# A residual added by an accumulating transfer instead of by VectorE

## The diff under test

`shift_x` is gone, and `xs` keeps the plain input. VectorE writes product plus shift into `ys`. GpSimd then issues a transfer that reads the same tile of `x` from DRAM a second time and adds it to `ys` in place; SyncE stores the tile when that has landed. `ys` has four buffers instead of two. A load waits only for `centred`, and stands ahead of the store in SyncE's order. The last tile, which was stored in two halves, is now added and stored whole.

```diff
-        ys = sb("ys", [P, 2, T])
+        ys = sb("ys", [P, UNROLL, T])
...
-            def store(b, buf):
-                sp.wait_ge(y_done, b + 1)
+            def store(b, buf, adds):
+                sp.wait_ge(x_added[buf], 16 * adds)
                 sp.dma_start(out[bass.ds(b, 1), :, :].rearrange("b c t -> c (b t)"), ys[:, buf, :])\
                   .then_inc(y_stored[buf], 16)
...
             with sp.Fori(0, B // UNROLL - 1) as g:
                 for u in range(UNROLL):
-                    store(UNROLL * g + u, u % 2)
+                    sp.wait_ge(centred, UNROLL * g + (u + 1))
                     load(UNROLL * g + (u + UNROLL), u)
-            for b in range(B - UNROLL, B - 1):
-                store(b, b % 2)
-
-            for n, o in enumerate((0, HALF)):
-                sp.wait_ge(last_half_y_done, n + 1)
-                sp.dma_start(out[B - 1, :, o:o + HALF], ys[:, 1, o:o + HALF]).then_inc(y_stored[1], 16)
...
+                    store(UNROLL * g + u, u, g + 1)
+            for u in range(UNROLL):
+                store(B - UNROLL + u, u, B // UNROLL)
...
-            def add_x(b, u, stores):
+            def shift_product(b, u, stores):
 
                 dve.wait_ge(big_read, b + 2)
-                dve.wait_ge(shifted, b + 1)
                 if stores is not None:
-                    dve.wait_ge(y_stored[u % 2], 16 * stores)
-                nc.vector.tensor_tensor(ys[:, u % 2, :], scaled[:], xs[:, u % UNROLL, :], ALU.add)\
+                    dve.wait_ge(y_stored[u % UNROLL], 16 * stores)
+                nc.vector.tensor_tensor(ys[:, u % UNROLL, :], scaled[:], out_shift[:], ALU.add)\
                   .then_inc(y_done, 1)
...
-            def shift_x(b, u):
-
-                dve.wait_ge(centred, b + 1)
-                nc.vector.tensor_tensor(xs[:, u % UNROLL, :], xs[:, u % UNROLL, :], out_shift[:],
-                                        ALU.add).then_inc(shifted, 1)
...
             def inverse_deviation(b, par, steady):
 
+                if steady:
+                    pool.wait_ge(big_read, b)
+                    pool.wait_ge(y_done, b)
                 pool.wait_ge(var_eps_done, b + 1)
-                if steady:
-                    pool.wait_ge(big_read, b)
...
+            def add_x(b, buf):
+
+                pool.dma_start(ys[:, buf, :], x[bass.ds(b, 1), :, :].rearrange("b c t -> c (b t)"),
+                               accum_op=ALU.add).then_inc(x_added[buf], 16)
+
+            inverse_deviation(0, 0, False)
+            for b in range(1, UNROLL):
+                inverse_deviation(b, b % 2, True)
+                add_x(b - 1, b - 1)
+            with pool.Fori(1, B // UNROLL) as g:
+                for u in range(UNROLL):
+                    inverse_deviation(UNROLL * g + u, u % 2, True)
+                    add_x(UNROLL * g + (u - 1), (u - 1) % UNROLL)
+            pool.wait_ge(y_done, B)
+            add_x(B - 1, UNROLL - 1)
```

More of the change, by code:

```diff
@@ L105, in adaln_ffn @@
         x_loaded = [sem(f"x_loaded{n}") for n in range(UNROLL)]
-        y_stored = [sem(f"y_stored{n}") for n in range(2)]
+        y_stored = [sem(f"y_stored{n}") for n in range(UNROLL)]
+        x_added = [sem(f"x_added{n}") for n in range(UNROLL)]
         w_loaded = [sem(f"w_loaded{n}") for n in range(K)]
@@ L139, in adaln_ffn @@
         big_read = sem("big_read")
-        shifted = sem("shifted")
         y_done = sem("y_done")
@@ L144, in adaln_ffn @@
         last_half_scaled = sem("last_half_scaled")
-        last_half_y_done = sem("last_half_y_done")
         block = ctx.enter_context(nc.Block())
@@ L174, in _ @@
                 for u in range(UNROLL):
-                    store(UNROLL * g + u, u % 2)
+                    sp.wait_ge(centred, UNROLL * g + (u + 1))
                     load(UNROLL * g + (u + UNROLL), u)
-            for b in range(B - UNROLL, B - 1):
-                store(b, b % 2)
-            for n, o in enumerate((0, HALF)):
-                sp.wait_ge(last_half_y_done, n + 1)
-                sp.dma_start(out[B - 1, :, o:o + HALF], ys[:, 1, o:o + HALF]).then_inc(y_stored[1], 16)
-            sp.wait_ge(y_stored[0], 16 * (B // 2))
-            sp.wait_ge(y_stored[1], 16 * (B // 2 + 1))
+                    store(UNROLL * g + u, u, g + 1)
+            for u in range(UNROLL):
+                store(B - UNROLL + u, u, B // UNROLL)
+            for n in range(UNROLL):
+                sp.wait_ge(y_stored[n], 16 * (B // UNROLL))
         @block.scalar
@@ L482, in window @@
                 take_h(i + 1, u + 1, True)
[L483 to L486, removed]
+                shift_product(i - 1, u - 1, stores)
                 variance(i, u % 2, steady or i >= 2)
-                shift_x(i + 1, u + 1)
                 low_part(i + 1, (u + 1) % 2, True)
                 sum_chunks(i + 1, (u + 1) % 2, True)
-            for i in range(1, UNROLL):
-                window(i, i, (i - 1) // 2 if i >= 3 else None, False)
+            for i in range(1, UNROLL + 1):
+                window(i, i, None, False)
             with dve.Fori(1, B // UNROLL - 1) as g:
-                for u in range(UNROLL):
-                    window(UNROLL * g + u, u, (UNROLL // 2) * g + (u - 1) // 2, True)
-            for u in range(UNROLL):
+                for u in range(1, UNROLL + 1):
+                    window(UNROLL * g + u, u, g, True)
+            for u in range(1, UNROLL):
                 i = B - UNROLL + u
@@ L502, in _ @@
                     take_h(i + 1, u + 1, True)
-                add_x(i - 1, u - 1, (i - 1) // 2)
+                shift_product(i - 1, u - 1, B // UNROLL - 1)
                 variance(i, u % 2, True)
                 if i + 1 < B:
-                    shift_x(i + 1, u + 1)
                     low_part(i + 1, (u + 1) % 2, True)
@@ L510, in _ @@
             dve.wait_ge(rstd_done, B)
-            dve.wait_ge(shifted, B)
-            dve.wait_ge(y_stored[1], 16 * (B // 2 - 1))
+            dve.wait_ge(y_stored[UNROLL - 1], 16 * (B // UNROLL - 1))
             for n, o in enumerate((0, HALF)):
@@ L519, in _ @@
                 dve.wait_ge(last_half_scaled, n + 1)
-                nc.vector.tensor_tensor(ys[:, 1, cols], scaled[:, cols], xs[:, UNROLL - 1, cols],
-                                        ALU.add).then_inc(last_half_y_done, 1)
+                last = nc.vector.tensor_tensor(ys[:, UNROLL - 1, cols], scaled[:, cols],
+                                               out_shift[:, cols], ALU.add)
+            last.then_inc(y_done, 1)
         @block.gpsimd
@@ L536, in inverse_deviation @@
             def inverse_deviation(b, par, steady):
-                pool.wait_ge(var_eps_done, b + 1)
                 if steady:
                     pool.wait_ge(big_read, b)
+                    pool.wait_ge(y_done, b)
+                pool.wait_ge(var_eps_done, b + 1)
                 nc.gpsimd.tensor_tensor(rstd[:, par:par + 1], var_eps[:, par:par + 1], neg_half[:],
                                         ALU.pow).then_inc(rstd_done, 1)
[L544 to L548, removed]
+            def add_x(b, buf):
[11 more added lines that the diff above has]
+            add_x(B - 1, UNROLL - 1)
 _INS = ["x", "itok_B_0_7", "fside_8xS_0", "L0_cond_weights", "L0_ffn_weight", "L0_ffn_gamma",
```

## The program it belongs to

```python
w = weights[subjects]; b = bias[subjects]
h = jnp.einsum('bct,bcd->bdt', x, w) + b[:, :, None]
mean = jnp.mean(h, axis=-1, keepdims=True)
var = jnp.mean(jnp.square(h - mean), axis=-1, keepdims=True)
hn = (h - mean) * jax.lax.rsqrt(var + EPS) * ln_weight + ln_bias
quant_w = jnp.sign(weight)
scale = jnp.max(jnp.abs(weight))
out = jnp.einsum('bsk,ok->bso', hn, quant_w)
return x + out * scale * gamma + beta
```

## Where the time went without the edit

| | |
|---|---|
| time, median of 3 runs | 1230.78 (1230.27 to 1230.95) |
| profiled execution: span | 1226.7 |
| granted TensorE clock, mean | 1.000 of full speed |
| ScalarE busy | 902.4 (74%) |
| VectorE busy | 1033.5 (84%) |
| GpSimd busy | 186.0 (15%) |
| VectorE, `shift_x` (L386), 128 instructions | 155.7, 1217 ns each |
| VectorE, `add_x` (L367), 127 instructions | 154.5, 1216 ns each |
| HBM read, written | 73.41 MB, 67.11 MB |
| share of 16 DMA engines' time in the main queue | 32.5% |
| chain that ended last | TensorE 95%, VectorE 2%, DMA 1% |

### One profiled run, no edit

One profiled execution on the slowest core, in us unless ns is written; L12 is line 12 of the kernel. 1 busy time (PEld: TensorE's weight loads), 2 busy tenths in 40 slices (PEclk: granted clock), 3 DMA queues, 4 the chain that ended last, 5 costly groups with the idle time before them and its releaser, 6 DMA issues.

```text
span 1226.7 us, 20776 instructions
## 1 busy us (share of the span) xinstructions
PE 1209.4 (99%) x6496; PEld 1039.6 (85%) x6497; DVE 1033.5 (84%) x924; ACT 902.4 (74%) x1802; POOL 186.0 (15%) x136
## 2 busy tenths in 40 slices
PE   6999999999999999999999999999999999999998
PEld 5888888888888888888888888888888888888886
DVE  7888888888888888888888888888888888888887
ACT  6677777777777777777777777777777777777773
POOL 0111111111111111111111111111111111111111
PEclk9999999999999999999999999999999999999999
DMA  7123322322332332233233223223323322332331
GB/s 274 69 104 119 120 103 106 132 104 103 124 115 103 114 125 103 103 131 108 103 120 120 103 108 131 103 103 126 114 103 116 123 103 103 128 112 103 122 119 69
DMA packets 41724, 140.67 MB, mean 115 GB/s; under 512 B 6385, under 2 KB 7410, under 8 KB 41714
## 3 DMA queue, kind: packets, MB, share of 16 engines
q1 hardware_dynamic: 39632, 140.53, 32.5%
q10 hardware_dynamic: 2082, 0.01, 0.1%
HBM read 73.41 MB, written 67.11 MB: 115 GB/s over the span
## 4 chain that ended last, share of the span: by engine, by line
PE 95%; DVE 2%; DMA 1%; issue 1%; ACT 1%; SPq 0%; DVEq 0%; POOL 0%; ACTq 0%
PE big_ps L299 75%; PE h_ps L270 18%; PE var_ps L280 1%; DMA bias_dev<-in_fside_8xS 1%; DVE h L378 0%; ACT hw L222 0%; SPq L162 0%; DVE sq_part L402 0%; ACT hi L214 0%; DVE lo L394 0%; DVE w_max L429 0%; DVE xs L386 0%; DVEq L373 0%; DVE bias_dev L445 0%; DVE scaled L468 0%
## 5 line engine op out<-in xcount | busy, mean ns | idle before, releaser
L299 PE MATMUL big_ps<-signT,hi 128*128 128x512 f32 x2064 | 650.2, 396 | 2.1 <-DVE signT L416 2.1
L299 PE MATMUL big_ps<-signT,lo 128*128 128x512 f32 x2064 | 640.0, 391 | 0.0
L299 PEld LDWEIGHTS big_ps<-signT,lo 128*128 128x128 f32 x2064 | 387.7, 188 | 82.8
L299 PEld LDWEIGHTS big_ps<-signT,hi 128*128 128x128 f32 x2064 | 378.3, 188 | 76.1 <-DVE signT L416 2.3
L222 ACT ACTIVATE hw<-h,lnw_t 128x128 f32<-128x128 f32 x1024 | 314.3, 389 | 134.4 <-DVE h L378 134.4
L541 POOL TENSOR_TENSOR rstd<-var_eps,neg_half 128x1 f32<-128x1 f32 x128 | 184.9, 1445 | 998.4 <-DVE var_eps L410 991.6
L394 DVE TENSOR_TENSOR lo<-hw,hi 128x1024 fp32r<-128x1024 f32 x129 | 158.1, 1226 | 161.1 <-ACT hi L214 161.1
L270 PEld LDWEIGHTS h_ps<-subj_w,xc 128*128 128x128 f32 x2048 | 249.0, 192 | 9.9
L402 DVE TENSOR_REDUCE sq_part<-sq 128x128 f32<-128x1024 f32 x128 | 254.1, 1985 | 0.0
L199 ACT ACTIVATE x_copy<-xs 128x1024 f32<-128x1024 f32 x128 | 135.4, 1058 | 155.7 <-DMA xs<-in_x 155.7
L270 PE MATMUL h_ps<-subj_w,xc 128*128 x2048 | 249.6, 275 | 0.0
(11 more groups left out here) (27 smaller groups left out, 72.5 us busy)
## 6 DMA issues: line engine op xcount, KB each, us to landing
xs<-in_x SPq DMA_DIRECT2D x128, 512.0 KB, 3.8
out<-ys SPq DMA_DIRECT2D x127, 512.0 KB, 2.9
w_rows<-in_L_ffn_weight SPq DMA_DIRECT2D x8, 512.0 KB, 7.7
subj_w<-in_L_cond_weights SPq DMA_DIRECT2D x1, 512.0 KB, 12.4
bias_dev<-in_fside_8xS SPq DMA_DIRECT2D x1, 512.0 KB, 13.2
out_gain<-in_L_ffn_gamma SPq DMA_DIRECT2D x1, 512.0 KB, 8.8
out_shift<-in_L_ffn_beta SPq DMA_DIRECT2D x1, 512.0 KB, 9.6
out<-ys SPq DMA_DIRECT2D x2, 256.0 KB, 2.0
```

The lines of the kernel that those rows point to most:

```text
L299: return nc.tensor.matmul(big_ps[:, par, o:o + HALF], part[:, par, k * P:(k + 1) * P], signT[:, k, o:o + HALF], start=(k == 0 and part is hi),
```

## On the chip

| | before | after |
|---|---|---|
| time, median of 6 runs | 1230.86 (1230.27 to 1231.56) | 1234.89 (1234.31 to 1235.49) |
| profiled execution: span | 1226.7 | 1232.9 |
| VectorE busy | 1033.5 | 890.8 |
| GpSimd's power for the inverse deviation, mean of one | 1445 ns | 558 ns |
| from VectorE's last instruction to the end of the span | 2.6 | 8.8 |

What follows compares the result with a forecast made beforehand. The prediction took TensorE to bound the kernel, busy 1209.4 of 1226.7 us. Its terms, 5.7 for the accumulation + 0.9 for the store - 1.0 at the start = 5.6 us on 1230.8, gave 1236.4 us, range 1233.6 to 1241.5.

Steps and rivals of the forecast that it cites:

- The freed VectorE time becomes waiting: Steady windows: about 1.2 us freed per VectorE window becomes more waiting for ScalarE's high half; 127 windows give back nothing.
- The loads have a window to spare, so the accumulation stops nobody: Steady windows: accumulation has about one window, 9.4 us, before the load queued behind the store is late; no stall expected.
- The accumulation at the end takes 5.7 us: End of kernel: accumulation alone between VectorE and store, at least a load's 3.8 us, up to twice that; 5.7 us lost.
- The whole store costs 0.9 us more than the last half: End of kernel: storing the whole last tile takes 2.9 us where the last half took 2.0; 0.9 us lost.
- the start gives back 1.0 us: Start of kernel: three VectorE additions leave the chain, ScalarE's high half limits next; 1 us gained, not the whole 3.6.
- The far case: Steady windows: an accumulation longer than a window, about 9.4 us, would hold up the loads in every window.

## Looking back

### Why the prediction was right in direction, and where its size was off

Forecast was a loss of 5.6 us, to 1236.4 (range 1233.6 to 1241.5); measured was 4.0 us, to 1234.89, with an interval of 3.2 to 5.8 that holds the forecast. **The main cause is the end of the kernel: the last tile's accumulating transfer stands alone between VectorE's last instruction and the store, 5.7 us in which no compute engine has work left.** Behind VectorE's last instruction the span went on for 8.8 us, before for 2.6. With the last tile alone finished on VectorE again, and 127 tiles still accumulated, the kernel took 1229.83 us, the same as the kernel before beside it (1230.23; ratio 0.9989 to 1.0007); with the last tile alone accumulated in the old kernel, it took 1236.37 us, a ratio of 1.0057 (1.0044 to 1.0070).

- *The freed VectorE time becomes waiting.* Right. VectorE lost 142.7 us of work, its wait for ScalarE's high half grew from 161.1 to 304.2 us, and the time between the same two projections, 121 windows apart, was 1126.10 us before and after.
- *The loads have a window to spare, so the accumulation stops nobody.* Right that it stops nobody: ScalarE's wait for loads fell from 155.7 to 2.2 us in total, with DMA traffic up from 115 to 168 GB/s. But most of that window is used up. In a steady window of the trace the transfer was issued 1.5 us behind VectorE's output (605.70 against 604.18), the store 5.71 us behind that and the load 0.6 us behind the store, and the load then landed about 1.0 us before ScalarE took the tile.
- *The accumulation at the end takes 5.7 us, as the middle between a load's 3.8 us and twice that.* Right in size, 0.30 us to GpSimd's start and 5.41 us to the store, but partly by luck: it was the middle of a span from 3.8 to 7.6 us, and the 0.30 us was not in it. The two parts of the transfer are now known: with the accumulation left out it landed after 3.6 instead of 5.4 us, so the adding costs 1.8 us. The Trainium skill, "DMA: Bandwidth & Descriptors", section "Anatomy of one DMA — SWDGE (gpsimd) path", gives a transfer issued from GpSimd 2.0 us plus its bytes over 436e3, in microseconds, an estimate of 3.2 us for 512 KB; the 3.6 us of the plain transfer is near it, and the 5.4 us of the accumulating one is not.
- *The whole store costs 0.9 us more than the last half.* Too much: the tail grew by 6.2 us, of which 5.7 are the accumulation and GpSimd's start, so 0.5 is left.
- *Without VectorE's first additions of the shift to `x`, the start gives back 1.0 us.* Right on the chain: from VectorE's `h` to the third sum of squares it went from 8.80 to 7.96 us, 0.84 less, and 0.21 us came a window later. In time the gain is open. With those additions only moved to where VectorE waits, and no accumulating transfer, the old kernel took 1229.20 us against 1230.67, 1.5 us less (0.7 to 3.0 by the interval), although its chain gained only about 0.5 us. So something besides the chain seems to cost the old kernel time, and the prediction had no term for it. Two candidates were seen in traces. In the changed kernel with the additions put back, TensorE waited 1.61 us at the start and its granted clock was then 0.53 for 3.6 us, which made that product 1.4 us longer; the old kernel waits 1.51 us there, the changed one 0.96. And TensorE's first projection, at about 21 us, took 2.50 us in the profiled execution of the old kernel, 2.86 in the changed one's and 3.62 with the additions moved. The old kernel's executions spread from 1228.55 to 1232.72 us in one set and from 1229.48 to 1231.75 in the other, those with the additions moved from 1228.31 to 1229.43; which of the two is behind that isn't shown, since no slower execution of the old kernel left a trace.

By the traces the sum is 6.2 - 1.05 = 5.1 us, and the two parts measured alone give 6.1 - 1.5 = 4.6; both lie in the measured interval of 3.2 to 5.8. Of the 1.6 us between forecast and measured, the terms explain 0.5, most of it the store; the other 1.1 us lies within the interval, and its cause is open. The far case, an accumulation longer than a window that holds up the loads, didn't come, but its threshold was set too high: with 1.0 us to spare beside a transfer of 5.4 us, ScalarE would start to wait at about 6.4 us, and would wait the 1.05 us that it waited before at about 7.5, both estimates from that one window, and not only at a window of 9.3.

### What to carry to other kernels

Work taken from an engine that waits in each window is worth only what it frees at the start and the end, so look there first, on both sides of the ledger. A transfer put between the last result and its store is paid in full once: keep the last tile on the old way, which took the loss back here and gained nothing beyond it, and mind the tile before it, whose store stands in the same queue (1.0 us by the trace here). And additions that are needed early can be moved into a wait instead of being removed, which gave 1.5 us here (0.7 to 3.0), although one of them slowed a GpSimd instruction beside it by 0.54 us.

### What the hardware showed that was not expected

- An accumulating packet holds a DMA engine twice as long as a plain one from the same queue: 354 against 174 ns, 33.1% against 16.3% of the engines' time for the same 67 MB. Landing grows less, 5.4 against 3.6 us.
- GpSimd's power of a 128 x 1 column, which gives the inverse deviation, took 1445 ns with VectorE's two-input addition beside it, 558 ns when that was removed, and 1378 ns when it was put back. That addition reads both inputs from SBUF. The Trainium skill, "SBUF — State Buffer", section "Who interferes with whom", says that a VectorE instruction with two SBUF inputs contends with a GpSimd instruction that reads SBUF; the trace agrees, with 0.8 to 0.9 us, though no run here had an instruction with one such input in its place. The power was off the path in the windows, and cost 0.54 us on it when an addition was moved beside the first power.
- TensorE's granted clock fell in two traces: to 0.53 for 3.6 us after a wait of 1.61 us (the changed kernel with the additions put back), and to 0.50 from 19 to 24 us after a wait of 2.45 us (the old kernel with the first additions moved). In the profiled execution of the kernel before, a wait of 1.51 us at the first of these places was followed by no fall.
